# Top-k threshold search of a transformer kernel: four counts with eight candidates in place of three with sixteen, and the flag's place in the order

## The diff under test

The number of counts goes from 3 to 4, with a step of 0.4 after the third, and the window of candidates from 16 to 8, so that a head takes one MAX8 and no MATCH_REPLACE8. The limit aimed at moves with the window. GpSimd computes each limit from bases that it carries along. In slots without certain stages, the sum of the flag is moved to the end of TensorE's slot, and VectorE's fetch of it to just before the selection; in the other slots both stay where they were.

```diff
--- before.py
+++ after.py
@@ -42,9 +42,9 @@
 NSLOT = P // DH
 MAX_ROW = len(SLOT_Q) * DH
 
-COUNTS = 3
-STEPS = (1.0, 0.5)
-WINDOW = 16
+COUNTS = 4
+STEPS = (1.0, 0.5, 0.4)
+WINDOW = 8
 AIM = TOPK - 0.5 - WINDOW / 2
 REACH = WINDOW / 2 - 0.5
 FAR = (REACH + 0.25) ** 2
@@ -488,13 +488,13 @@
         spread = sb("spread", [P, H])
         step_size = sb("step_size", [P, 2, COUNTS - 1, H])
         first_limit = sb("first_limit", [P, 2, H])
-        next_limit = sb("next_limit", [P, 2, 2, H])
+        next_limit = sb("next_limit", [P, 2, COUNTS - 1, H])
 
         scores = sb("scores", [P, NS, N])
         rest = sb("rest", [P, N])
         signs = sb("signs", [P, N], BF16)
         sums = sb("sums", [P, NR, COUNTS])
-        limit = sb("limit", [P, NR, 3])
+        limit = sb("limit", [P, NR, 6])
         rank = sb("rank_at", [P, NR])
         far = sb("far", [P, NR], BF16)
         far_rows = sb("far_rows", [1, NR])
@@ -538,8 +538,7 @@
 
         def counts_in(n, half):
 
-            return [(head, j) for head, j in ((n + 3, half), (n + 2, 2) if half == 0 else (None, 2))
-                    if head is not None and 0 <= head < HEADS]
+            return [(head, j) for head, j in ((n + 3, half), (n + 2, 2 + half)) if 0 <= head < HEADS]
 
         count_order = [c for n in range(-S_AHEAD, HEADS) for half in range(2) for c in counts_in(n, half)]
 
@@ -550,6 +549,10 @@
         def part(b, own, older):
 
             marks = ring_marks(own, older)
+
+            def flag_first(n):
+
+                return any(r in (12, 23) for r, _ in stages_at(n, own, older)) or any(q == 1 for q, _ in qstages_at(n, own))
 
             def runs_before(r):
 
@@ -871,7 +874,7 @@
                             score(n + S_AHEAD)
                         if own and 0 <= n - LAG < HEADS:
                             score_turned(n - LAG)
-                        if own and 0 <= n + 1 < HEADS:
+                        if own and 0 <= n + 1 < HEADS and flag_first(n):
                             count_far(n + 1)
                         for r, t in stages_at(n, own, older):
                             middle(r, t)
@@ -881,6 +884,8 @@
                             last(r, t)
                         for q, t in qstages_at(n, own):
                             q_last(q, t)
+                        if own and 0 <= n + 1 < HEADS and not flag_first(n):
+                            count_far(n + 1)
                     if own:
                         fold(HEADS - 1)
 
@@ -932,7 +937,7 @@
                             at = first_limit[:, n // H % 2, n % H:n % H + 1]
                         else:
                             act.wait_ge(s["limit_set"], counted_upto(n, j - 1))
-                            at = limit[:, n % NR, (None, 0, 2)[j]:][:, 0:1]
+                            at = limit[:, n % NR, j - 1:j]
                         if counts[0] >= 1:
                             act.wait_ge(s["counted"], counts[0])
                         counts[0] += 1
@@ -1064,11 +1069,11 @@
                             link(nc.gpsimd.tensor_tensor(first_limit[:, half, :], first_limit[:, half, :], spread[:, :], ALU.add))
 
                             last = first_limit[:, half, :]
-                            for i in range(2):
+                            for i in range(COUNTS - 1):
                                 link(nc.gpsimd.tensor_scalar(spread[:, :], step[:, i, :], -aim(t), 1.0, ALU.mult, ALU.mult))
                                 ins = nc.gpsimd.tensor_tensor(next_limit[:, half, i, :], last, spread[:, :], ALU.add)
                                 last = next_limit[:, half, i, :]
-                                if i == 0:
+                                if i < COUNTS - 2:
                                     link(ins)
                                 else:
                                     ins.then_inc(s["guess_ready"], 1)
@@ -1077,23 +1082,37 @@
 
                         return (t + 1) * P - 2 * AIM
 
+                    bases = {}
+
                     def correct(n, j):
 
                         t, r, h = n // H, n % NR, n % H
                         pool.wait_ge(s["counted"], counted_upto(n, j))
                         at = sums[:, r, j:j + 1]
-                        step = step_size[:, t % 2, min(j, 1), h:h + 1]
+                        if j > 0 and j < COUNTS - 1:
+                            pool.wait_ge(s["pool_step"], bases[n, j - 1])
+                        if j < COUNTS - 1:
+                            step = step_size[:, t % 2, j, h:h + 1]
                         if j == 0:
-                            nc.gpsimd.tensor_scalar(limit[:, r, 1:2], at, step, next_limit[:, t % 2, 1, h:h + 1], ALU.mult, ALU.add)
-                            nc.gpsimd.tensor_scalar(limit[:, r, 0:1], at, step, next_limit[:, t % 2, 0, h:h + 1], ALU.mult, ALU.add)\
+                            nexts = [next_limit[:, t % 2, i, h:h + 1] for i in range(3)]
+                            nc.gpsimd.tensor_scalar(limit[:, r, 0:1], at, step, nexts[0], ALU.mult, ALU.add).then_inc(s["limit_set"], 1)
+                            nc.gpsimd.tensor_scalar(limit[:, r, 3:4], at, step, nexts[1], ALU.mult, ALU.add)
+                            nc.gpsimd.tensor_scalar(limit[:, r, 4:5], at, step, nexts[2], ALU.mult, ALU.add).then_inc(s["pool_step"], 1)
+                        elif j == 1:
+                            nc.gpsimd.tensor_scalar(limit[:, r, 1:2], at, step, limit[:, r, 3:4], ALU.mult, ALU.add)\
                               .then_inc(s["limit_set"], 1)
-                        elif j == 1:
-                            nc.gpsimd.tensor_scalar(limit[:, r, 2:3], at, step, limit[:, r, 1:2], ALU.mult, ALU.add)\
+                            nc.gpsimd.tensor_scalar(limit[:, r, 5:6], at, step, limit[:, r, 4:5], ALU.mult, ALU.add)\
+                              .then_inc(s["pool_step"], 1)
+                        elif j == 2:
+                            nc.gpsimd.tensor_scalar(limit[:, r, 2:3], at, step, limit[:, r, 5:6], ALU.mult, ALU.add)\
                               .then_inc(s["limit_set"], 1)
                         else:
                             link(nc.gpsimd.tensor_scalar(rank[:, r:r + 1], at, k["root"][:, 0:1], k["guess"][:, t, 3:4], ALU.mult, ALU.add))
                             nc.gpsimd.tensor_scalar(far[:, r:r + 1], rank[:, r:r + 1], rank[:, r:r + 1], FAR, ALU.mult, ALU.is_gt)\
                               .then_inc(s["limit_set"], 1)
+                        if j < 2:
+                            steps[0] += 1
+                            bases[n, j] = steps[0]
 
                     def negate(n):
 
@@ -1372,7 +1391,7 @@
                             last.then_inc(s["drained"], 1)
 
                     for n in slots(own, older):
-                        if own and 0 <= n < HEADS:
+                        if own and 0 <= n < HEADS and flag_first(n - 1):
                             fetch_far(n)
                         if own and 0 <= n + COPY_AHEAD < HEADS:
                             copy_scores(n + COPY_AHEAD)
@@ -1381,6 +1400,8 @@
                         for q, t in qstages_at(n, own):
                             if q != 2:
                                 qstage(q, t)
+                        if own and 0 <= n < HEADS and not flag_first(n - 1):
+                            fetch_far(n)
                         if own and 0 <= n < HEADS:
                             select(n)
                         for r, t in stages_at(n, own, older):
```

## The program it belongs to

```python
# layer 0 attention, H = 16 heads of 16, N = 1024, EPS2 = 0.0487
scores = (einsum('bihk,bjhk->bhij', qh_re, kt_re) + einsum('bihk,bjhk->bhij', qh_im, kt_im)) / sqrt(dh)
scores = scores * exp(log_decay)[None, None, :, :]
scores = where(tril[None, None, :, :], scores, -inf)
attn = softmax(scores, axis=-1)
kk = max(1, ceil(EPS2 * N))                 # 50
vals, _ = top_k(attn, kk)
mask = (attn >= vals[..., -1:]).astype(attn.dtype)
masked = attn * mask
attn = masked / maximum(masked.sum(-1, keepdims=True), 1e-09)
out = einsum('bhij,bjhd->bihd', attn, v).reshape(B, N, D) @ Wo
# then: x = x + out; x = x + butterfly_ffn(layernorm(x));
#       x = x + linear_attention(layernorm(x)); x = x + top1_of_8_experts(layernorm(x))
```

## Where the time went without the edit

| what | before |
|---|---|
| time, median of 3 runs (lowest to highest) | 4144.58 us (4139.34 to 4145.34) |
| profiled execution: its time, its span | 4149.56 us, 4147.8 us |
| mean granted clock of TensorE, of full speed | 0.755 |
| TensorE busy (matmuls) | 3176.8 us, 77% |
| VectorE busy | 3166.2 us, 76% |
| ScalarE busy | 2606.4 us, 63% |
| GpSimd busy | 1758.7 us, 42% |

### Its profile

One profiled execution on the slowest core, in us unless ns is written; L12 is line 12 of the kernel. 1 busy time (PEld: TensorE's weight loads), 2 busy tenths in 40 slices (PEclk: granted clock), 3 DMA queues, 4 the chain that ended last, 5 costly groups with the idle time before them and its releaser, 6 DMA issues. The chain is left out here.

```text
span 4147.8 us, 72696 instructions
## 1 busy us (share of the span) xinstructions
PE 3176.8 (77%) x23504; PEld 2501.4 (60%) x23504; DVE 3166.2 (76%) x8248; ACT 2606.4 (63%) x5852; POOL 1758.7 (42%) x4119
## 2 busy tenths in 40 slices
PE   2478887777767778887777888778876688877787
PEld 1356666566656666665655666656664566666666
DVE  5677889996468888989347788899925878899961
ACT  0566678765466667777346677677735667776751
POOL 2654444432455444343245544443324544544320
PEclk8567778767777777777767787777876687887787
DMA  3000000000000000000000000000000000000000
GB/s 112 1 1 4 4 4 4 1 3 5 4 4 2 4 4 4 4 3 1 6 4 4 4 4 2 4 4 3 3 7 4 1 4 4 4 3 2 3 3 3
DMA packets 23933, 25.07 MB, mean 6 GB/s; under 512 B 6278, under 2 KB 22679, under 8 KB 23450
## 3 DMA queue, kind: packets, MB, share of 16 engines
q1 hardware_dynamic: 13198, 12.11, 1.0%
q10 hardware_dynamic: 10252, 7.39, 0.6%
HBM read 15.30 MB, written 4.19 MB: 5 GB/s over the span
## 5 line engine op out<-in xcount | busy, mean ns | idle before, releaser
L940 ACT ACTIVATE signs<-scores,limit 128x384 bf16<-128x384 f32 (+7 forms) x1024 | 792.2, 774 | 162.9 <-POOL limit L1088 83.6
L1087 POOL TENSOR_SCALAR limit<-sums,step_size,next_limit 128x1 f32<-128x1 f32 x512 | 200.9, 392 | 1476.9 <-ACT signs L940 1475.4
L1266 DVE MAX8 tops<-rest 128x8 f32<-128x384 f32 (+7 forms) x1024 | 779.6, 761 | 36.4 <-DVE rest L1259 1.2
L948 ACT ACTIVATE probs<-ring 128x512 f32<-128x512 f32 (+3 forms) x768 | 376.2, 490 | 383.5 <-PE ring L699 354.6
L698 PE MATMUL ring<-qT,kT 128*128 128x128 bf16 x2304 | 411.1, 256 | 148.0 <-ACT oT L897 88.9
L940 ACT ACTIVATE signs<-scores,first_limit 128x512 bf16<-128x512 f32 (+7 forms) x512 | 396.8, 775 | 107.1 <-ACT probs L948 95.8
L1259 DVE SCALAR_TENSOR_TENSOR rest<-scores,limit 128x512 f32<-128x512 f32 (+7 forms) x512 | 420.6, 822 | 12.8 <-DVE X L1350 2.0
L1221 DVE TENSOR_SCALAR_CACHE_REDUCE scores<-sring 128x512 f32<-128x512 f32 (+3 forms) x768 | 399.6, 543 | 36.1 <-PE sring L672 35.3
L699 PE MATMUL ring<-identb,drop 128*128 128x128 bf16 x2304 | 411.0, 256 | 0.0
L698 PEld LDWEIGHTS ring<-qT,kT 128*128 128x128 bf16 x2304 | 272.4, 119 | 213.7 <-issue 146.2
L819 PE MATMUL ring<-xgT,w 128*128 128x128 f32 x2048 | 383.6, 312 | 2.8 <-ACT unsentT L897 2.6
(11 more groups left out here) (194 smaller groups left out, 7407.5 us busy)
## 6 DMA issues: line engine op xcount, KB each, us to landing
w<-in_W ACTq DMA_DIRECT2D x2, 2048.0 KB, 11.2
X<-in_x SPq DMA_DIRECT2D x32, 128.0 KB, 2.1
out<-X SPq DMA_DIRECT2D x32, 128.0 KB, 1.7
down_rows<-in_W_con ACTq DMA_DIRECT2D x1, 1024.0 KB, 6.1
up_rows<-in_W_expT SPq DMA_DIRECT2D x1, 1024.0 KB, 11.5
w_qkv<-in_WqkvT SPq DMA_DIRECT2D x1, 768.0 KB
down_tree<-in_down_tree ACTq DMA_DIRECT2D x1, 512.0 KB
up_tree<-in_up_tree SPq DMA_DIRECT2D x1, 512.0 KB
```

Source lines behind the costliest of these rows:

```text
L940: nc.scalar.activation(signs[:, 0:width], scores[:, n % NS, 0:width], ACT.Sign, bias=at, scale=-1.0, accum_out=sums[:, n % NR, j:j + 1]).t ...
L948: nc.scalar.activation(probs[:, ex[0] % NP, 0:cw], ps[:, 0:cw], ACT.Exp, scale=1.0 / SCALE)\
L1266: nc.vector.max(tops[:, i:i + 8], left).then_inc(s["dve_step"], 1)
```

## On the chip

Run time went up by 11.8%.

| what | before | after |
|---|---|---|
| time, median | 4144.96 us (4139.34 to 4149.45, 4 runs) | 4634.02 us (4627.51 to 4637.40, 4 runs) |
| ratio, 95% interval | | 1.1179 (1.1159 to 1.1198) |
| profiled execution: time, span | 4149.56, 4147.8 us | 4637.40, 4635.7 us |
| mean granted clock | 0.755 | 0.715 |

The account below looks back on a forecast made before the run. The prediction saw a pipeline with no one bound, VectorE pacing wide rows; about half of the floor's fall, 25 us for each of four batches, 100 us in all, gives 4040 us, between 3940 and 4200.

Parts of the forecast that it names:

- What was removed and added: Per head: 1.50 us off VectorE (770 us over 512 heads), about 400 us more on ScalarE, three short operations on GpSimd.
- So ScalarE takes VectorE's place ... a floor 6 us lower per 125: Widest rows, about 15 heads per 125 us: VectorE falls to about 84 us, ScalarE rises to about 112; 5% lower.
- half of the fall of that floor: Whole kernel: about half the busiest engine's fall becomes saved time, 25 us for each of four batches, 100 us.
- the middle stretch: Between wide and narrow rows: VectorE's 109.8 us gives way to about 102 on ScalarE and 101 on TensorE, 6%.
- The longer chain of counts ... gives some back: Between ScalarE and GpSimd: the added count loses some of the gain, with no size of its own.
- Relief of VectorE: Selection in each head: one MAX8 (761 ns) and the MATCH_REPLACE8 (742 ns) leave VectorE, 1.50 us per head.
- At narrow rows TensorE stays, for nothing to 2%: Narrow rows: TensorE (97.9 us) stays near the pace, so the change gains nothing to 2%.
- The move of the flag: TensorE's slot: its flag wait (25.0 us a batch) leaves the middle, VectorE waits for the whole slot; counted even.
- The branch: Heads redone on VectorE, about 9.8 us each: 250 us at 5% of heads, about 4250 us; chance of slower 0.23.

## Review

### Why the prediction was wrong

The main cause of the 489 us is the fourth count of every head: put alone into the kernel before, it took that from 4148.4 us (as timed beside these runs; 4145.0 in the table) to 4486.7 us, +338. It costs this because TensorE waits for work that stands behind the counts on ScalarE and for limits and flags that come later from GpSimd, and because its matmuls ran at a lower granted clock. The second cause is that the window of 8 candidates missed in 34 of 512 heads, where a flag then starts a new search, +248 (4386.2 us with the flag never set, 4634.0 with it). The shorter selection gave back 97 (4486.7 to 4389.3 us), and the flag's new place nothing (4389.3 and 4386.2 us without the searches, 4630.5 and 4634.0 with them). These runs form a chain from one kernel to the other, so they add up to the 486 us between 4148.4 and 4634.0 us; each size holds beside the settings that it was measured with.

**What was removed and added was nearly right.** The forecast had 770 us of MAX8 and MATCH_REPLACE8 off VectorE, about 400 us with the readout onto ScalarE, and three operations onto GpSimd without a price. With the flag never set VectorE was busy 2331.8 us against 3166.2 before, 834 less; ScalarE 3033.7 against 2606.4, 427 more; and GpSimd 2301.2 against 1758.7, 543 more.

**"So ScalarE takes VectorE's place ... a floor 6 us lower per 125": here it failed.** The forecast took the busiest engine of a stretch as what sets its time, and let half of the fall of that floor arrive. Its busy times for the widest rows came true: with the flag never set, the same 15 heads of the second batch keep ScalarE busy 109.6 us and VectorE 84.0, where 112 and 84 had been worked out. (In the middle stretch the changed kernel's ScalarE was busy 106.3 us, where about 102 had been given.) Yet these 15 heads took 131 us, and before 127. Window, length, busy us of TensorE's matmuls, its weight loads, VectorE, ScalarE and GpSimd, the granted clock; first before, then with the flag never set:

```profile
1852.00:1979.00 127.00, 99.66 (x785) 77.37 (x783) 120.73 (x224) 93.91 (x171) 45.20 (x104) 0.74 0.01 2
```
```profile
1976.00:2107.00 131.00, 99.34 (x794) 76.94 (x795) 84.02 (x180) 109.59 (x199) 57.89 (x144) 0.72 0.01 2
```

What TensorE waits for in that stretch shows why. First the kernel before, 1852 to 1979 us, then the changed one with the flag never set, 1976 to 2107 us (us in total, times, longest):

```profile
PE sring L669 <- DVE scores L1221: 14.0, 8, 4.5
PE ring L599 <- ACT xn L907: 3.9, 1, 3.9
...
PE dring L706 <- POOL far L1095: 2.4, 2, 1.8
```
```profile
PE dring L709 <- POOL far L1111: 10.8, 3, 5.3
PE ring L602 <- ACT xn L912: 6.1, 1, 6.1
PE ring L701 <- ACT oT L902: 5.8, 2, 3.8
PE ring L701 <- ACT scratch L965: 3.4, 1, 3.4
PE dring L709 <- DVE scratch L1348: 2.6, 2, 2.1
...
PE sring L672 <- DVE scores L1240: 0.2, 1, 0.2
```

The wait for VectorE is gone, 14.0 to 0.2 us, as forecast. In its place TensorE waits longer for what ScalarE copies and computes and for the flag (far). So it is over the whole run: from the kernel before to the one with the flag never set, TensorE's idle time that VectorE ended fell from 304.8 to 139.3 us, that which ScalarE ended grew from 488.7 to 800.8 us, and that which GpSimd ended from 131.3 to 222.8 us. Together that is 238 us more, of a span that grew by 239, while its matmuls were busy only 11 us longer (3176.8 and 3187.7 us). ScalarE runs its operations in a fixed order, and in a slot, the work of one head, the counts stand ahead of copies that empty TensorE's PSUM buffers. This is one slot of the same stretch, ScalarE first:

```profile
2038.78 1.15 ACT L945 ACTIVATE signs<-scores,first_limit 128x1024 bf16<-128x1024 f32 x1 [0.20 <-ACT probs L953]
...
2040.11 1.15 ACT L945 ACTIVATE signs<-scores,limit 128x1024 bf16<-128x1024 f32 x1
...
2041.26 0.58 ACT L912 ACTIVATE xn<-qT,shift,rstd 128x256 f32<-128x256 f32 x1
2041.75 1.13 ACT L945 ACTIVATE signs<-scores,limit 128x1024 bf16<-128x1024 f32 x1
...
2043.07 1.15 ACT L945 ACTIVATE signs<-scores,limit 128x1024 bf16<-128x1024 f32 x1
2044.12 0.18 ACT L945 ACTIVATION_READ_ACCUMULATOR signs<-scores,limit 128x1 f32 x1
2044.22 0.36 ACT L902 ACTIVATE oT<-ring 128x256 f32<-128x256 f32 x1
```
```profile
2044.72 0.26 PE L701 MATMUL ring<-qT,kT 128*128 128x128 bf16 x1 [3.78 <-ACT oT L902]
```

TensorE stands still for 3.78 us until the copy behind four counts is through, and each count holds that copy back by some 1.3 us more. In the same slot of the kernel before the copy began 4.10 us after the first count, here 5.44 us, and there TensorE waited for VectorE instead:

```profile
1910.80 1.15 ACT L940 ACTIVATE signs<-scores,first_limit 128x1024 bf16<-128x1024 f32 x1 [0.20 <-ACT probs L948]
...
1914.90 0.36 ACT L897 ACTIVATE oT<-ring 128x256 f32<-128x256 f32 x1
```
```profile
1916.25 1.22 PE L669 MATMUL sring<-kT,qT 96*128 96x512 bf16 x2 [4.47 <-DVE scores L1221]
```

So a wait for VectorE was exchanged for one on ScalarE. ScalarE's time costs without the chain of counts as well: one more pass of ScalarE in the kernel before, whose result nobody reads, cost 186 us. The trace of before held the warning: in the same list from which the forecast took 26.1 us of waits for VectorE and 25.0 for the flag, the largest wait of TensorE was one for ScalarE.

```profile
PE ring L599 <- ACT xn L907: 55.7, 16, 7.6
```

The Trainium skill says in "Perfetto Trace Analysis", section "Identifying the Most-Contended Engine", that the engine with the highest occupancy is to be optimized first. In this case VectorE led the wide rows with 118.8 of 125 us, and making it lighter by 770 us of MAX8 and MATCH_REPLACE8 gave 97 us. The same page, section "Optimization Strategy", has the gaps on the engine that one works on looked up, and what will signal their end; TensorE was not the busiest engine of the wide rows, and yet the gaps that explain the time here are those before its instructions, most of which ScalarE ended.

**"The longer chain of counts ... gives some back" was named and much undersized.** It was covered by the half of the fall that was not to arrive, some 100 us together. GpSimd's three operations, with results that nobody reads, cost 50 us, and ScalarE's pass 186. Some 100 us more appear only when the fourth count is real, above all in the four narrow row tiles (the first 64 of a batch's 128 heads). They don't lie in TensorE's idle time. TensorE's wait for the flag grew over the run from 119.8 to 286.2 us, but the time outside its matmuls grew by 206 us in all, as much as with the two parts alone (144 and 61). They lie in its matmuls: the same 23504 were busy 3306.8 us at a mean granted clock of 0.725 with the fourth count alone, 3176.8 us at 0.755 before, and 3211.1 us at 0.753 with ScalarE's pass alone. Whether the chain of counts brought the lower clock about was not separated.

**Relief of VectorE arrived another way than the sum had it.** With four counts in both, the shorter selection took TensorE's waits for VectorE's copies of the scores from 68.2 to 6.2 us, but its waits for the flag rose from 286.2 to 360.3 us, and the time outside its matmuls didn't fall (1177 and 1193 us). In this split the 97 us lie in the matmuls, busy 3306.8 us at 0.725 and 3203.2 us at 0.735. These are the two waits with the shorter selection:

```profile
PE dring L709 <- POOL far L1109: 360.3, 190, 10.5
```
```profile
PE sring L672 <- DVE scores L1238: 6.2, 13, 1.0
```

**"At narrow rows TensorE stays, for nothing to 2%" was wrong in sign.** With the flag never set, the heads of row tiles 1 and 2 (256 and 384 columns, of up to 1024) came every 5.26 and 7.16 us, before every 4.70 and 6.60 us: 12% and 8% longer. A count there is short, but not cheap: 402 ns and 186 ns of readout at 128 columns on ScalarE. VectorE was spared as much, 295 ns of MAX8, 92 of MATCH_VALUE_LOAD and 276 of MATCH_REPLACE8, but little of TensorE's idle time ended on it. Of that time in row tile 1, per head, VectorE ended 0.22 us before, ScalarE 0.87 and GpSimd 0.63; with the flag never set it was 0.06, 1.31 and 0.91.

**The move of the flag was counted as even, and is.** It took 3 us off without the searches and added 4 us with them, below the spread of the runs.

**The branch was the forecast's rival, and it came true beside a sum that was wrong already.** It gave 9.8 us for each search and 250 us at 5% of the heads; on top of the forecast of 4040 us that makes 4290 us, not the 4250 that it names. Measured were 6.6% of the heads, 12.6 us each (428 us for 34), and 248 us of time after VectorE had caught up on the rest. A search was longer because they fell more often on the wide rows, with 883 ns for a MAX8 and 864 for a MATCH_REPLACE8 in the mean, and because of the value loads, copies and gaps between them. The extra count was to halve the largest error, and in these 34 heads it did not. The trace of before, in which no head missed a window of 16, could not tell how many would miss one of 8.

### What to carry to other kernels

A busy share is no slack if the engine works in a fixed order and others wait on work that stands late in it: price an added operation by what is queued behind it, and look in the trace at who waits there. Relief of the busiest engine need not shorten anybody's idle time: before pricing it, see which engine's work ends the next wait behind the one that goes. Here 770 us less work brought 97 us, and TensorE's idle time stayed as long, ended by others. A fast path with a fallback needs a count of misses at the new setting before it is priced: 6.6% of misses cost two and a half times what the fast path saved.

### What the runs showed of the hardware

- MAX8 goes with the width, at 295 ns for 128 columns of float32 and 1228 ns for 1024; a pass of Sign on ScalarE goes from 402 to 1148 ns, and its readout adds 186 ns at any width.
- The branch that isn't taken leaves no gap on VectorE that stands out: at 896 columns the next operation began within 0.04 us of the end of the MAX8 ahead of it. These are two rows of the changed kernel's timeline, in a head without a search:

```profile
4278.30 1.09 DVE L1285 MAX8 tops<-rest 128x8 f32<-128x896 f32 x1
4279.43 0.23 DVE L1305 SCALAR_TENSOR_TENSOR pick<-place,rank_at,tops 128x8 f32<-128x8 f32 x1
```

- The mean granted clock went with the share of time in which TensorE was busy in three kernels: 0.755 at 77% (before), 0.735 at 73% (changed, flag never set), 0.715 at 70% (changed). But the share alone doesn't give it: with ScalarE's unread pass added to the kernel before it was 0.753 at 74%, and with the fourth count added 0.725 at 74%.
